# GpSimd's scatter behind the norm's root, and TensorE's constant blocks ahead of a transpose or gone, in the last steps of a decoder layer

## The diff under test

It acts from step 72 (`NB + 8`) on. On GpSimd, `scatter` comes after `token_of` in the step rather than ahead of the third norm's root. On TensorE, the constant block of lag 7 is left out; the one of lag 5 stands at the end of a step, just ahead of `xT_of` with lag 10, in place of at its start; and its last step is 74 in place of 75.

```diff
+        def after_loads(i):
+            return isinstance(i, int) and i >= NB + 8
...
                 at(i, p, 10, scaled, 0)
                 at(i, p, 8, qk_low)
-                at(i, p, 15, scatter)
+                if not after_loads(i):
+                    at(i, p, 15, scatter)
                 at(i, p, 13, ln_rstd_of, 2)
                 at(i, p, 7, ln_rstd_of, 0)
                 at(i, p, 13, ln3_shift_of)
                 at(i, p, 10, ln_rstd_of, 1)
                 at(i, p, 12, scaled, 1)
                 at(i, p, 14, token_of)
+                if after_loads(i):
+                    at(i, p, 15, scatter)
                 at(i, p, 7, add_out_bias, 0)
                 at(i, p, 11, add_out_bias, 1)
                 at(i, p, 10, q2_low)
...
             def late(i, lag, piece, *args):
 
-                if isinstance(i, int) and NB <= i - lag and i <= NB + 11:
+                if isinstance(i, int) and NB <= i - lag and i <= NB + 10:
                     piece(i - lag, *args)
...
                 at(i, p, 5, project_qkv, ...)
-                late(i, 5, busy_pj, ...)
+                if not after_loads(i):
+                    late(i, 5, busy_pj, ...)
...
                 at(i, p, 7, project_kv2, ...)
-                late(i, 7, busy_pj, ...)
+                if not after_loads(i):
+                    late(i, 7, busy_pj, ...)
...
                 at(i, p, 6, values, 0, ...)
+                if after_loads(i):
+                    late(i, 5, busy_pj, ...)
                 at(i, p, 10, xT_of, 2, ...)
```

More of the change, by code:

```diff
@@ L1327, in step @@
                 at(i, p, 5, project_qkv, ((val2_ready, -2),), ((ctxT_ready, -2),), ((xT_ready[0], 1),), ((val_ready, 0),))
-                late(i, 5, busy_pj, ((val2_ready, -2),), ((ctxT_ready, -2),), ((xT_ready[0], 1),), ((val_ready, 0),))
+                if not after_loads(i):
+                    late(i, 5, busy_pj, ((val2_ready, -2),), ((ctxT_ready, -2),), ((xT_ready[0], 1),), ((val_ready, 0),))
                 at(i, p, 6, nmT_of, 0, ((nmT_ready[1], -2),), ((qkT_ready, 1),), ((qkT2_ready, -2),), ((nmT_ready[0], 0),))
@@ L1347, in step @@
                 at(i, p, 7, project_kv2, ((ctxT_ready, 1),), ((xT_ready[0], 4),), ((val_ready, 3),), ((val2_ready, 0),))
-                late(i, 7, busy_pj, ((ctxT_ready, 1),), ((xT_ready[0], 4),), ((val_ready, 3),), ((val2_ready, 0),))
+                if not after_loads(i):
+                    late(i, 7, busy_pj, ((ctxT_ready, 1),), ((xT_ready[0], 4),), ((val_ready, 3),), ((val2_ready, 0),))
                 two_turns(i, p, self_exp, 6, 0, 1, (((sexp_done[1][0], -2),), ((smax_done[1][1], -1),), ((sh_hid, -4),), ((smax_done[0][0], 1),), ((sexp_done[0][0], 0),)),
```

## What the kernel has to compute

```python
x = x + _L0_attn_ref(_layernorm(x), ...)             # 16 heads of 8, x is (64, 128, 128)
x = x + _L0_xattn_ref(_layernorm(x), ctx_1024, ...)  # ctx_1024 is (64, 77, 128)
x = x + _L0_ffn_ref(_layernorm(x), ...)
# in the last:
probs = softmax(x @ router_w)                        # 8 logits a row
top1_val, top1_idx = top_k(probs, 2)[..., 0]
routed = sum over e of (top1_idx == e) * (x @ up_w[e] * silu(x @ gate_w[e])) @ down_w[e]
shared = (x @ shared_up_w * silu(x @ shared_gate_w)) @ shared_down_w
return 2.0 * top1_val[..., None] * routed + shared
```

## Baseline

| what | value |
|---|---|
| median of 3 executions | 1100.79 us (1100.34 to 1103.35) |
| the profiled execution | 1099.68 us |
| its span in the profile | 1097.6 us |
| TensorE matmul, busy | 1040.1 us (95%) |
| TensorE weight loads | 888.0 us (81%) |
| VectorE | 858.7 us (78%) |
| ScalarE | 731.3 us (67%) |
| GpSimd | 628.4 us (57%) |
| step 72 to the tile table, on TensorE | about 849 to 880 us of the span |

### Profiler output for the unedited kernel

The page is one execution under the profiler, slowest core; times in us unless marked ns, Lnnn a source line. Parts: engine busy times, 40 slices in busy tenths (PEclk is TensorE's granted clock), DMA queues, the critical chain, the costliest instruction groups (busy, mean ns, idle before and its releaser), DMA issues.

```text
span 1097.6 us, 50361 instructions
## 1 busy us (share of the span) xinstructions
PE 1040.1 (95%) x16352; PEld 888.0 (81%) x16353; DVE 858.7 (78%) x2853; ACT 731.3 (67%) x1557; POOL 628.4 (57%) x1488
## 2 busy tenths in 40 slices
PE   2789999999999999999999999999999879999995
PEld 1567888888888888888888888888887879999995
DVE  3368888888888888888888888888886547777774
ACT  0367777777777777777777777777775235555552
POOL 0355766666676666666666666666654214444443
PEclk9899999999999999999999999999999989999998
DMA  5132210101101001100011000111100132222220
GB/s 102 48 92 73 58 38 27 27 25 26 34 25 25 25 25 34 26 25 25 25 33 27 25 25 25 26 34 26 29 23 26 40 79 63 77 67 69 71 68 5
DMA packets 66668, 44.50 MB, mean 41 GB/s; under 512 B 24135, under 2 KB 61451, under 8 KB 66592
## 3 DMA queue, kind: packets, MB, share of 16 engines
q1 hardware_dynamic: 55424, 30.35, 11.0%
q0 software_dynamic: 5312, 12.18, 3.3%
q10 hardware_dynamic: 5856, 0.99, 0.7%
HBM read 23.96 MB, written 18.29 MB: 39 GB/s over the span
## 4 chain that ended last, share of the span: by engine, by line
PE 88%; issue 2%; POOL 2%; DVE 1%; ACT 1%; DMA 0%; SPq 0%; POOLq 0%; DVEq 0%; ACTq 0%
PE pv L1190 11%; PE scores L1077 6%; PE scores L1374 6%; PE scores L1232 6%; PE scores L1379 6%; PE ro L1391 6%; PE scores L1239 5%; PE ro L1247 5%; PE st L1302 5%; PE scores L1111 4%; PE pj L1213 4%; PE ro L1207 3%; PE ro L1199 3%; PE scores L1103 3%; PE ro L1287 3%; PE scores L1085 2%
## 5 line engine op out<-in xcount | busy, mean ns | idle before, releaser
L992 ACT ACTIVATE arena<-scores 128x1024 f32<-128x1024 f32 (+1 forms) x256 | 261.8, 1023 | 55.8 <-PE scores L1111 49.4
L669 DVE TENSOR_REDUCE arena<-scores 128x8 f16<-128x1024 f32 (+1 forms) x256 | 254.4, 994 | 25.1 <-PE scores L1085 15.2
L914 ACT ACTIVATE arena<-st 128x128 f16<-128x128 f16 (+2 forms) x256 | 155.0, 605 | 21.2 <-PE st L1324 11.8
L1190 PE MATMUL pv<-arena 128*32 128x128 f32 (+1 forms) x4096 | 138.6, 276 | 0.3 <-ACT arena L992 0.3
L449 POOL TENSOR_TENSOR arena<-arena,neg_half 128x1 f32<-128x1 f32 x192 | 107.3, 559 | 28.8 <-POOL arena L440 10.5
L1190 PEld LDWEIGHTS pv<-arena 128*32 128x32 f32 (+1 forms) x4096 | 104.0, 109 | 14.9 <-ACT arena L992 0.8
L914 ACT ACTIVATE arena<-arena 128x512 f16<-128x512 f32 (+2 forms) x192 | 92.5, 482 | 3.0 <-DVE arena L710 1.4
L676 DVE STREAM_TRANSPOSE arena<-pv 128x256 f32<-128x256 f32 x128 | 57.0, 445 | 47.1 <-PE pv L1190 47.1
L550 POOL DMA_INDIRECT out_dram<-x_tile x70 | 69.4, 992 | 39.1 <-POOL carried L549 26.7
L1077 PEld LDWEIGHTS scores<-causal 32*128 32x128 bf16 x2048 | 47.3, 92 | 53.8 <-issue 52.4
L440 POOL TENSOR_TENSOR arena<-arena,eps 128x1 f32<-128x1 f32 x192 | 36.4, 189 | 81.4 <-DVE arena L651 81.4
(11 more groups left out here) (175 smaller groups left out, 2800.2 us busy)
## 6 DMA issues: line engine op xcount, KB each, us to landing
x_tile<-xs SPq DMA_DIRECT2D x70, 129.0 KB, 2.1
arena<-arena SPq DMA_DIRECT2D x512, 4.0 KB
arena<-in_x_dram SPq DMA_DIRECT2D x64, 64.0 KB, 2.2
out_dram<-pay SPq DMA_DIRECT2D x64, 64.0 KB, 2.3
arena<-in_ctx_dram SPq DMA_DIRECT2D x64, 38.5 KB
w_gate<-in_L_ffn_gate_w_dram SPq DMA_DIRECT2D x7, 256.0 KB, 2.9
w_up<-in_L_ffn_up_w_dram SPq DMA_DIRECT2D x7, 256.0 KB, 3.1
w_down<-in_L_ffn_down_w_dram SPq DMA_DIRECT2D x7, 256.0 KB, 4.0
```

The costliest lines, as they stand in the source:

```text
L669: v.tensor_reduce(nmax[:, n, :].rearrange("p (m r s) -> p r m s", r=2, s=SLOT)[:, u, :, 0:HG], pair(s)[:, :, 0:HG * keys].rearrange("p m ( ...
L914: return a.activation(to, of, ACT.Copy)
L992: a.activation(e32[0:rows, 2 * n + u, :], scores[0:rows, 1024 * s:1024 * (s + 1)], ACT.Exp).then_inc(sexp_done[n][u], 1)
L1190: last = t.matmul(pv[SLOT * j:SLOT * (j + 1), 0:2 * P].rearrange("p (c a y) -> p a c y", a=2, y=SLOT)[:, a], vals[0:rows, p, at0:at0 + SLO ...
```

## Expected

The prediction took one long chain from engine to engine in the drain as the bound; gains of 1.1 us and losses of 1.05 us summed to zero within 0.1 us, giving 1100.7 us, between 1099.0 and 1103.0.

## On the chip

The kernel needs nearly the same time, 0.48% more.

The changed kernel takes 1107.19 us, the median of 17 executions (1101.68 to 1112.64), against 1102.07 us (1099.46 to 1103.70, 17 executions) for the kernel before on the same chips. The ratio is 1.0048, with a 95% interval of 1.0032 to 1.0064: slower, by about half a per cent. The spread grew too.

A forecast was written before the change was run, and what follows sets the result against it.

The forecast's parts named there:

- the strongest way to the other side: TensorE's clock falls in the drain, remaining work and first tiles run longer: near 1105 us; slower by over 0.3% had 0.10.
- the blocks that go are worth only what they stand in front of: In the drain, TensorE's idle time is waiting, so removed constant blocks count only for the work they hold up.
- the lag 7 block of step 72 (at 855.05 us) and the one after the last positions: Two constant blocks on TensorE in the drain, said to lie beside the chain: gain nothing.
- a row that warned of it: Profile row near the start: after a stretch about as idle, TensorE's clock fell to the lower level.
- steps 73 and 74 would be busy about two thirds: TensorE in the drain: with fewer constant blocks it is busy only about two thirds of these steps.
- the first tiles would run longer: After the drain: if the clock falls there, the first tiles also run longer; part of the 1105 us way.
- The prediction's likeliest case: Whole kernel: time within 0.3% of the kernel before, expected 1100.7 us; chance 0.85.
- The scatter ahead of GpSimd's low parts: Step 73: the scatter, about 1.8 us, delays the low parts of q and k; transposes wait some 0.8 us.
- GpSimd's root ahead of the scatter: Step 76: the scatter holds GpSimd until 864.14, the norm's sums are ready at 863.88; gain about 0.25 us.
- The router behind its transpose: Step 73: the block behind the transpose delays the router 0.35 to 0.4 us after its operand is there; a gain.
- The last positions: Ahead of them two blocks run where one will; mark ready at 872.96, start at 873.55; gain 0.5 us.
- The moved block: Step 72: it stands between the last values and a ready transpose, which comes 0.6 us later, the router about 0.25.

## Review

### Why the prediction was wrong

The prediction took the change for a matter of the waits on the chain of work that sets the end of the first stage, summed them to zero within 0.1 us and named the fall of TensorE's clock as the strongest way to the other side, at 1105 us, an estimate; slower by over 0.3% had a chance of 0.10. That way is the one the kernel took.

**The main cause.** With constant matmuls gone from the last steps of the first stage (the drain), TensorE idles more there (7.0 us of the 38.6 from the router in step 71 to the constant blocks behind the last positions, against 4.2 of 34.1 before), its granted clock falls to 0.50, and the matmuls of the chain take longer. In the profiled execution of the changed kernel some 13 us of the 20 from 862 to 882 us ran at the lower level, and none in the trace of before, whose clock is 1.00 in every window from 800 to 880 us; the gate matmuls of the shared expert took 2.05 us in place of 1.14. The mean clock over many executions says the same: the median is 0.980 over 19 executions after, and 0.986 over 54 of before. That is 13 us more at the lower level, worked out as 0.006 x 1105 / 0.5. With TensorE's gaps filled by constant matmuls in the changed kernel, the clock was back at 0.986 and the time at 1103.5 us (changed 1107.2, before 1102.2). With nothing but the lag 7 block taken out of the kernel before, the clock was at 0.9825 and the time at 1104.7 us. The profiles of the eight kernels, one execution of each, stand in the same order by clock and by length of the drain:

| kernel | granted clock, router in step 71 to the constant blocks behind the last positions | router in step 71 to the first tile, us |
|---|---|---|
| before | 1.00 | 44.7 |
| changed, lag 7 block back | 1.00 | 45.5 |
| changed, gaps filled | 1.00 | 45.9 |
| before, scatter moved | 0.95 | 46.3 |
| before, lag 7 block gone | 0.90 | 46.9 |
| changed, scatter at its old place | 0.86 | 47.9 |
| changed, lag 5 block at its old place | 0.86 | 49.2 |
| changed | 0.82 | 50.0 |

**The step that failed.** It said that "the blocks that go are worth only what they stand in front of", and that the lag 7 block of step 72 (at 855.05 us) and the one after the last positions lie beside the chain and are worth nothing. As queued work this is so in the traces: the values of step 72 start 2.59 us behind the shared expert's down projection with the block of 855.05 us ahead of them, and 2.59 with only the lag 7 blocks gone; from the last positions to the first tile it took 11.71 and 12.15 us in the two profiles with a lag 7 block behind the positions, and 11.68 to 12.17 in the six without. But the blocks were also what kept TensorE busy across its waits, and taking out the four lag 7 blocks alone cost 2.5 us. The block of step 72 filled a wait of 1.11 us for ScalarE. In the four profiles without it, one execution each, the clock fell within some 2 us of that wait; in the four that have it, it did not fall there. The prediction had a row that warned of it: in that window, near 37 us, the clock fell, after TensorE had been busy 4.85 us of the 8 from 28 to 36 us (61%), and behind it the clock was 0.50. These are its neighbours in the trace of before:

```profile
28.00:30.00 2.00, 1.47 (x10) 1.05 (x8) 1.32 (x5) 0.37 (x1) 0.42 (x1) 1.00 0.00 0
30.00:32.00 2.00, 1.20 (x9) 1.04 (x9) 0.00 (x0) 0.91 (x2) 1.18 (x3) 1.00 0.11 33
32.00:34.00 2.00, 0.62 (x8) 0.45 (x8) 0.00 (x0) 0.64 (x1) 1.77 (x5) 1.00 0.00 0
34.00:36.00 2.00, 1.56 (x34) 0.99 (x34) 0.89 (x1) 0.39 (x1) 0.00 (x0) 1.00 0.00 0
...
38.00:40.00 2.00, 2.00 (x11) 2.00 (x11) 0.69 (x4) 0.61 (x3) 1.45 (x2) 0.50 0.01 2
```

It reckoned that steps 73 and 74 would be busy about two thirds, which can be worked out from the same trace: 13.43 us of the 17 from 858 to 875 us, less two constant blocks of 1.06 us each, is 67%. It then gave the fall a tenth. That the first tiles would run longer did not come true: the first tile's gate took 2.05 us at a granted clock of 0.50 in both profiles, and the second stage was 1.0 us shorter after. The prediction's likeliest case should have had the clock falling in part of the executions. It also looked at later steps: the first fall came at 862 us, behind the waits of 0.97 and 1.11 us in step 72.

**The waits were sized about right.** The scatter ahead of GpSimd's low parts was to cost TensorE 0.8 us: it cost 0.95 (1.34 to 2.29 us from the router's start to the transposes). GpSimd's root ahead of the scatter was to gain 0.25 us: with the scatter moved alone, TensorE's last wait for the norm's rows was 1.56 us in place of 1.77, so 0.2. The router behind its transpose was to gain up to 0.4 us: in step 74, where the clock was in full, 1.17 us became 0.79 between the transpose's start and the router's. The last positions were to gain 0.5 us: with the blocks' change alone, where the clock was in full at that point, 2.11 us from the shared expert's down projection in place of 2.75, so 0.64. The moved block was to delay the last transpose of step 72 by 0.6 us and the router behind it by 0.25: with the gaps filled and the clock in full, that router started 2.74 us behind the values in place of 2.38, so 0.36. A gain that the prediction did not count, the earlier router at the head of step 72 (1.14 us became 0.80), was lost to a wait for the rows of maxima: TensorE idled 0.97 us there, and 0.40 before. With the lag 7 block back and the clock in full, the last positions came 33.66 us behind the router of step 71 in place of 32.59; less the 0.64 us that the two blocks ahead of them still cost there, waits and order make the changed kernel some 0.4 us longer, an estimate from these rows, where the prediction had zero. The scatter's move may carry some clock risk of its own: by itself it left the median within noise, at 1102.6 against 1102.3 us, but its one trace has a fall of some 3 us in step 74, and two of ten executions were at 1109 us or more with a low mean clock.

**How the loss adds up.** By medians the whole change costs 5.1 us. The changed kernel with its gaps filled is still 1.3 us above the kernel before; that part is waits and order, and some 0.6 us of it is the block put back ahead of the last positions. The other 3.7 us came back when the gaps were filled and the clock with them. Between the two profiled executions the stretch from the router in step 71 to the first tile's transpose grew from 44.7 to 50.0 us; with the lag 7 block put back in the changed kernel, in an execution whose clock stayed in full, it took 45.5 us.

**What stays open.** The profile is one execution of each kernel, and the others are known only by their time and mean clock, which takes in the whole execution and not the drain alone. Why 4 of 19 executions of the changed kernel escape, with times and clocks like those of before, is not known; nor why putting back the lag 7 block alone left three of ten above 1109 us, nor what share of the loss is the scatter's.

### What to carry to other kernels

A matmul whose result nobody reads may be holding the clock (here four such blocks, taken out of the kernel before, brought the median of the mean clocks from 0.986 to 0.9825 and cost 2.5 us): before removing one that lies off the chain, look at TensorE's waits on both sides of it and at the granted clock in windows of a few microseconds, in the stretch itself and where the same kernel idled as much. When a wait cannot be removed, filling it cost next to nothing here (33.74 us to the last positions with five blocks more, 33.66 without); when a filler stands in front of work that is ready, move it into a wait rather than drop it. Judge such a change by many executions and their mean clock, since one profile may show the lucky case: with the lag 7 block put back the profiled execution took 1102.96 us with the clock in full through the drain, and three others took over 1109 us.

### What the runs showed of the hardware

- The clock fell in the drain although no single wait of TensorE before the first fall was longer than 1.11 us, and the 2-us windows ahead of it were busy between 52% and 83% (1.03, 1.65 and 1.24 us of 2.00 from 856 to 862 us). How busy a stretch was did not decide it alone: the kernel before kept its clock, in its profile, through 10 us with less work and a wait of 1.77 us. First the changed kernel's stretch ahead of the fall, then that of before:

```profile
850.00:860.00 10.00, 8.17 (x112) 7.04 (x111) 5.94 (x29) 4.17 (x9) 3.45 (x10) 1.00 0.08 23
...
860.00:870.00 10.00, 7.34 (x65) 6.93 (x63) 4.37 (x21) 2.45 (x8) 2.48 (x7) 1.00 0.06 21
...
866.07 0.33 PE L1207 MATMUL ro<-id,pay 128*128 128x128 f32 x1 [1.77 <-ACT pay L999]
```

- The time at the lower level differs between executions of one and the same program: the changed kernel's run from 1101.68 us at a mean clock of 0.986 to 1112.64 us at 0.976. The runs show this spread, and not what causes it.
- An indirect DMA issued by GpSimd held that engine 1.5 to 1.8 us in all, with its carry of 0.19 us, the gap of 0.25 to 0.51 us ahead of the issue and 1.08 us for the issue; GpSimd's low parts, behind it in program order, started 1.4 us later for it, counted from the router in step 71.
